# Value products two steps behind the scores instead of one, in the third layer's attention

**Profiler page.** How to read it: one execution, slowest core, us unless ns; L and a number is a source line. 1 busy time by engine, 2 the same in 40 slices (tenths; PEclk the granted TensorE clock), 3 DMA queues, 4 the chain that set the end, 5 groups by cost and what they waited for, 6 DMA issues and landing times. The chain is left out here.

```text
span 7253.4 us, 88306 instructions
## 1 busy us (share of the span) xinstructions
PE 5896.3 (81%) x28490; PEld 3604.4 (50%) x28490; DVE 3454.5 (48%) x7194; ACT 2755.7 (38%) x5562; POOL 555.8 (8%) x856
## 2 busy tenths in 40 slices
PE   5999999499959999978999779995899934467856
PEld 2555555355625545534555457773566612234433
DVE  3433444322225335444666522224455567768787
ACT  2444444122225445434556310000455411168750
POOL 1000000102110000001111000000000000024430
PEclk9999999599979999988999889997899955589875
DMA  1000000009910000000000010000000000000000
GB/s 38 0 0 0 0 0 0 12 20 319 315 61 0 0 0 0 0 32 0 1 0 0 1 38 0 0 0 30 1 0 0 0 12 0 0 7 1 1 2 23
DMA packets 91269, 165.83 MB, mean 23 GB/s; under 512 B 29891, under 2 KB 58500, under 8 KB 91012
## 3 DMA queue, kind: packets, MB, share of 16 engines
q1 hardware_dynamic: 83972, 147.53, 6.1%
q0 software_dynamic: 7168, 16.80, 0.8%
HBM read 143.29 MB, written 21.02 MB: 23 GB/s over the span
## 5 line engine op out<-in xcount | busy, mean ns | idle before, releaser
L2624 DVE TENSOR_REDUCE a_negmax<-a_S 128x2 f32<-128x1024 f32 (+3 forms) x512 | 420.6, 823 | 897.8 <-PE a_S L2552 897.8
L2550 PE MATMUL a_S<-a_kT,a_qT 72*128 72x512 f32 (+7 forms) x2048 | 571.1, 488 | 70.2 <-ACT a_prob L2607 41.3
L2607 ACT ACTIVATE a_prob<-a_S,a_negmax 128x512 f32<-128x512 f32 (+3 forms) x1024 | 530.2, 524 | 175.9 <-DVE a_negmax L2624 174.7
L1799 PE MATMUL f1s_D<-f1s_down,f1s_hT 128*128 128x256 f32 x2304 | 501.5, 380 | 15.0 <-DVE f1s_hT L1730 15.0
L1799 PEld LDWEIGHTS f1s_D<-f1s_down,f1s_hT 128*128 128x128 f32 x2304 | 436.4, 190 | 86.8 <-issue 28.1
L935 POOL TENSOR_TENSOR a_weights<-a_weights,triT 128x128 f32<-128x128 f32 x512 | 258.3, 534 | 2566.0 <-DVE a_weights L1100 2566.0
L992 DVE TENSOR_REDUCE a1f_negmax<-a1f_V 128x1 f32<-128x512 f32 x512 | 329.7, 686 | 229.0 <-PE a1f_V L1375 226.9
L1398 PE MATMUL a_A<-a_q_stacked,a_k_stacked 128*128 128x512 f32 (+3 forms) x1024 | 371.6, 408 | 27.2 <-ACT a_weights L1250 27.1
L2583 PE MATMUL a_T<-ident,a_prob 128*128 128x128 f32 x2560 | 365.8, 285 | 29.4 <-DVE a_prob L2642 26.2
L2550 PEld LDWEIGHTS a_S<-a_kT,a_qT 72*128 72x128 f32 (+1 forms) x2048 | 251.0, 195 | 233.8 <-ACT a_prob L2607 118.2
L2615 ACT ACTIVATE a_probT<-a_T 128x512 f32<-128x512 f32 x384 | 229.2, 597 | 320.2 <-PE a_T L2583 314.7
(11 more groups left out here) (473 smaller groups left out, 11010.3 us busy)
## 6 DMA issues: line engine op xcount, KB each, us to landing
moe_wg<-in_L_ffn_routed_gate_w SPq DMA_DIRECT2D x64, 512.0 KB, 5.9
moe_wu<-in_L_ffn_routed_up_w SPq DMA_DIRECT2D x64, 512.0 KB, 6.7
moe_wd<-in_L_ffn_routed_down_w SPq DMA_DIRECT2D x64, 512.0 KB, 5.8
moe_y_rows<-moe_y SPq DMA_DIRECT2D x64, 128.0 KB, 5.5
moe_x_rows<-f0s_xs SPq DMA_DIRECT2D x8, 512.0 KB, 2.9
f_saved<-h SPq DMA_DIRECT2D x1, 4096.0 KB, 13.6
f1s_down<-in_L_ffn_W_experts SPq DMA_DIRECT2D x8, 512.0 KB
r_old<-f_saved SPq DMA_DIRECT2D x8, 512.0 KB, 7.9
```

Of the source, the lines that this page charges most:

```text
L1799: last = nc.tensor.matmul(Dn[n_dn % 2][:, r * D:(r + 1) * D], hT[:, j, (q + r) * P:(q + r + 1) * P], down[i][e][:, j, :], start=j == 0, st ...
L2550: nc.tensor.matmul(s[:, e, 0:n], lhs(e, q), rhs(e)[:, 0:n], start=True, stop=False)
L2607: last = nc.scalar.activation(self.prob[:, j % 2, e, self.at[q]:self.at[q] + n], self.bank(self.unit(j, q))[:, e, 0:n], ACT.Exp, bias=self ...
L2624: self.nc.vector.tensor_reduce(self.negmax[:, j % 2, q, :], self.bank(u)[:, :, 0:(q + 1) * P], AX, ALU.max, negate=True).then_inc(self.max ...
```

**Starting point.**

| what | before |
|---|---|
| median of 3 runs | 7260.13 us |
| lowest and highest | 7249.3 and 7281.46 us |
| profiled execution, its own time | 7255.16 us |
| span of its profile | 7253.4 us |
| TensorE matmuls busy | 5896.3 us (81%) |
| TensorE weight loads busy | 3604.4 us (50%) |
| VectorE busy | 3454.5 us (48%) |
| ScalarE busy | 2755.7 us (38%) |
| GpSimd busy | 555.8 us (8%) |

**Computes.**

```python
def _L2_attn_ref(h, Wqvk, Wo):
    B, S, D, H = (2, 512, 256, 16)
    HD = D // H
    b, s, d = h.shape
    qvk = (h @ Wqvk).reshape(b, s, 3, H, HD)
    q, v, k = (qvk[:, :, 0], qvk[:, :, 1], qvk[:, :, 2])
    scores = jnp.einsum('bshi,bthi->bsth', q, k)
    mask = jnp.where(jnp.arange(s)[None, :] > jnp.arange(s)[:, None], jnp.float32(-jnp.inf), jnp.float32(0.0))
    scores = scores + mask[None, :, :, None]
    scores = scores / math.sqrt(d)
    weights = jax.nn.softmax(scores, axis=2)
    wv = jnp.einsum('bsth,bthi->bshi', weights, v).reshape(b, s, d)
    return wv @ Wo
...
h = h + _L2_attn_ref(_layernorm(h, axis=-1), L2_attn_Wqvk, L2_attn_Wo)
```

**Modification.** The third layer's attention is built with a ring of four weight tiles where it had two, and the lag for a ring of four without the squashed weights is two steps. The other two uses of the function keep their lags: one step with a ring of two, three steps with a ring of four and squashed weights.

```diff
@@ -785,7 +785,7 @@
     H, dh = SH, SD
     NV, NW = (1, 2) if squash else (2, 1)
     latent = rope is not None
-    LAG = ring - 1
+    LAG = {2: 1, 4: 2 if squash is None else 3}[ring]
     slots, prologue = narrow_units(latent, bool(squash))
     per_w = sum((a is not None) + (m is not None) + len(r) for a, m, r in slots)
     assert per_w % NW == 0
@@ -2764,7 +2764,7 @@
         layernorm_stats(c, "n4")
         w = a["L2_attn_Wqvk"]
         attention_narrow(c, "a2", {"q": w[:, 0:D], "v": w[:, D:2 * D], "k": w[:, 2 * D:3 * D], "o": a["L2_attn_Wo"]},
-                         True, 1.0 / float(np.sqrt(D)))
+                         True, 1.0 / float(np.sqrt(D)), ring=4)
         layernorm_stats(c, "n5")
         ternary_ffn(c, *(a["L2_ffn_" + n] for n in ("w1", "conv_w", "conv_b", "w2")))
         layernorm_stats(c, "n6")
```

**Predicted.** The prediction took TensorE to bound the third layer's attention. Of a best case of 10.2 + 15.1 = 25.3 us it counted 1 us, and it predicted 7259 us, range 7240 to 7280.

**After the run.** The kernel needs nearly the same time, 0.29% more.

The kernel took 7277.77 us (median of 19 runs, 7269.86 to 7309.68), against 7257.68 us for the kernel before in the same runs. The ratio is 1.0029, with a 95% interval from 1.0018 to 1.0040: 20 us slower, small but clear.

A forecast was written before the change was run, and what follows sets the result against it.

The forecast's parts named there:

- the wait which the change relaxes: Third layer's values waiting for their own step's exponential; claimed already met by the next step's second scores, matmuls losing nothing.
- TensorE bounds the stage: Third layer's attention: key scores and values show 0.0 idle, while exponentials stood idle 209.2 us and maxima 191.5 us.
- moving the finished quad by a step would be near to free, with 1 us gained: Copy and transposition of a finished quad come one step later; 1 us counted of a best case of 25.3 us.
- 25.3 us at best: Saving of 10.2 us at the values' weight loads plus 15.1 us before the transposing loads, 0.35%.
- the strongest way to slower: Finished quad queues on VectorE behind the rows of maxima; 31 quads at 744 ns add 23 us, giving 7283 us.
- The prediction of no change: Whole kernel at 7259 us; within 0.5% had chance 0.93, slower by over 0.5% had 0.04.

**Why the prediction was wrong.**

The main cause of the loss: with values two steps behind the scores, a finished quad is transposed and divided in the step in which VectorE also makes the rows of maxima (three operations that turn the transposed maxima of a later quad into the rows that its key scores read). VectorE gives the quad's bank back too late, and TensorE's second query score of the next step waits for it, 29 times by 0.6 us, 17.0 us in all. With the values kept one step behind and only the finish of the quad moved into that step, the loss was there too (stretch 697.1 us, against 671.2 before and 693.8 after the change). With the values two steps behind and the finish moved one step further, out of that step, it went: 676.0 us, and a time 1.0001 (0.9990 to 1.0011) of that before.

Not all of it is the rows. Told by starts alone, from the mask matmul in front to the second query score of each pair, the stage spent 14.4 us before and 32.5 us after the change. With only two of the three operations of the rows put behind the division it spent 19.3 us: 13.2 of the 18.1 us went. The 4.9 us that stayed fit the key scores behind the transposition: they span 128 queries there, where they spanned 256 in the kernel before, and so the query scores come sooner (1.0 us and not 1.1 us after the transposition's start).

- **That the wait which the change relaxes costs nothing** was right. The values showed no matmul idle before them, before or after, and four weight tiles with the old lag took 1.0000 (0.9988 to 1.0013) of the time before.
- **That TensorE bounds the stage** was right, and it is why the loss counts in full: 22.1 us more matmul idle, and a stretch longer by 22.6 us.
- **That moving the finished quad by a step would be near to free, with 1 us gained** is the step that failed. The sum looked at what the move could save: 10.2 us that the values' weight loads wait for exponentials and 15.1 us ahead of the quad's transposition, 25.3 us at best. Both waits are in the trace after as well, with 10.2 and 15.1 us. It gave the price only as the strongest way to slower, 23 us, with a chance of 0.04. That price was the right kind: a division behind the chain of the rows, and 31 quads held up. The forecast charged the chain's last operation, 0.744 us, each time; measured were 0.6 us, 29 times. That its 23 us come near the measured 20 us is partly luck, since 5.3 us of the loss came from a wait that isn't in it. It wasn't weighed against the slack, which the trace of the kernel before could have shown: there was none. The division, unhindered, ends 1.41 us after the transposition's start (its multiplication starts at 5511.55 and takes 0.42 us, the transposition starts at 5510.56), and the second query score starts 0.11 us after that end, 0.24 us behind the mask matmul in front of it, where 0.04 us is the undisturbed distance. Into this, two operations of 0.42 and 0.74 us were put between the transposition's start and the division.
- **The wait at the input's transposition, 5.3 us more,** wasn't in the forecast at all. This is TensorE's transposition of the next sequence's input, which waits for the bank that ScalarE empties when it copies the selected keys; it comes in steps 0 and 1 of a sequence. In step 1 the wide values (1.06 us for 512 queries) and the quad's transposition (0.66 us) stood between the selection of the keys and the input's transposition, and covered ScalarE's two copies all but 0.3 us. After the change only values for 128 queries (0.43 us) stand there, and step 1 has 6.9 of the 13.0 us. With the quad's transposition alone moved out of step 1, the idle of both steps was 9.4 us (7.7 before). With the keys selected first, so that one copy is waited for and not two, it fell from 13.0 to 8.8 us, and the stretch from 676.0 to 671.6 us.
- **The size.** The prediction of no change, 7259 us, stands against 7277.77 us. That is inside the stated range and inside half a per cent, but its interval (1.0018 to 1.0040) leaves no room for no change. The range held the time by its width, not by the account.

That VectorE had to finish the rows first is its order: the Trainium skill, page "PSUM — Partial Sum Buffer", in the section "Engine vs sequencer instructions", says that the queues of ScalarE, VectorE and GpSimd are strictly first in, first out. The trace agrees: the reciprocal began at 5537.43, 0.03 us after the last operation of the rows ended, though the transposition that it reads had started at 5536.17.

The repair inside the crowded step was misjudged as well. With the last two operations of the rows put behind the division, a stretch of 677 us was expected, and 689.0 us came. The next maxima then queued behind those operations. The added idle time in that run, 12.9 us against the kernel before (35.4 and 22.5 us, summed over the matmul groups), explains only part of the 17.8 us; the rest lies in time that the profile counts as matmul busy (658.5 against 653.3 us), whose ends are modelled. Starts assign it: the second query scores of the pairs took 4.9 us more than before, the first, which wait for the maxima, 8.0 us, and the idle at the input's transposition grew by 5.3 us, 18.2 us together.

With the quad finished a further step later and the keys selected first, the idle is 4.4 us above the kernel before (26.9 against 22.5 us) and the stretch only 0.4 us. The second query scores gave 4.4 us back (10.0 us by starts, against 14.4 before): that is the wait which the kernel before already had and which its profile counts as busy. What stays open is whether the kernel before, at its lag of one, could be rid of that wait; no run tried it, and 4 us would hardly be seen in the time.

**What to carry to other kernels.**

Moving one product to a later step moves everything that hangs on it: list the followers on each engine (copy, transposition, division, the release of the bank), and check what else that engine does in the step where they land. For each bank, compare the time until TensorE asks for it again with the time until the other engine, in its own order, gives it back; here the two met within 0.1 us, so the 0.6 us by which the division came later was paid each time. Compare starts for this, since a wait can hide in the modelled end of a matmul. A lag is worth having only where the products really wait; here they didn't, and the best that the moved work could do was to land where it disturbs nothing.

**What was not expected of the hardware.**

The execution's time ahead of the changed stage moves by 20 to 33 us between executions, where the program is the same: in the eight profiled ones the stage began at 5127.5 to 5136.5 us in five and at 5156.5 to 5160.3 us in three. Most of it comes from the first layer's attention. There, one group of matmuls took 222.9 us in the profiled execution of the kernel before and 243.4 us in that of the changed one, and the last of these matmuls began at 1168.4 and 1195.4 us; the groups view from 0 to 1600 us, before and then after:

```profile
L550 PE MATMUL a_S<-a_xT,a_dw 128*72 128x512 f32 x512 | 222.9, 596 | 0.0
```

```profile
L550 PE MATMUL a_S<-a_xT,a_dw 128*72 128x512 f32 x512 | 243.4, 640 | 0.0
```

With the ring of four alone it was 243.5 us, in a profiled execution of 7287.7 us whose changed stage was no longer than before; in the run with the quad finished a further step later it was 224.4 us. The granted clock in the stretch from 1000 to 1250 us was 0.97 of full speed where the group was short and 0.95 where it was long, so mostly the upper of its two levels, 2.4 GHz, in both. Both stretches are matmuls nearly throughout (237 of 250 us). What sets it wasn't tried. It does mean that a difference of 20 us in this kernel is read from the changed stage's own stretch, and not from two executions' times.
